# State-space input stage: softplus and time-step projection moved into the next chunk's in-projection

## The edit

It turns the loop of the chunks into straight code with one extra pass. In pass n the engines do the in-projection, the convolution and the SiLUs of chunk n, and the time-step projection, softplus and dt * xt of chunk n - 1; pass 4 holds only the second kind. Within a pass, softplus stands beside the eight x tiles, and the SiLUs stand beside the gate tiles. The convolution's running sum lives in PSUM, its last tap is written to xt in SBUF, and SiLU works in place there. Raw tiles live in a ring of four. Abs, Exp and Ln are each one instruction over four tiles (128x2048), and the softplus arithmetic on VectorE and GpSimd is done in pairs of tiles (128x1024). One subtraction per tile moves from VectorE to GpSimd, and the mask compares the exponential with a constant. The first copies and matmuls no longer wait for the projection's small weights; taps and biases are kept in a tile that held the router's weights and are loaded ahead of them. xt is stored once per chunk, dt and dt * xt once per pair.

```diff
-        scratch = sb("scratch", [P, 4, 4, CH], F32)
-        z, ex, lw, fix = (scratch[:, n] for n in range(4))
+        z, ex, lw, fix = (sb(n, [P, HALF, CH], F32) for n in ("z", "ex", "lw", "fix"))
+        u = fix
...
-        raw = sb("raw", [P, KI, CH + halo + 1], F32)
-        conv = sb("conv", [P, 2, CH], F32)
-        xt = sb("xt", [P, KI, CH], F32)
+        RING = 4
+        raw, tails = sb("raw", [P, RING, CH + halo + 1], F32), small[:, db_end:db_end + KI * halo].rearrange("p (m j) -> p m j", j=halo)
+        xt = sb("xt", [P, 2, KI, CH], F32)
...
+        conv = ps("conv", [P, CH], F32)
...
+        XPROJ_AT = KI + 2
...
+            def in_proj(n, m):
+                if m == 0:
+                    pe.wait_ge(xc_loaded[n % 2], 32 * (n // 2 + 1))
+                s = n * MT + m
+                if s >= 4:
+                    before, freed = divmod(s - 4, MT)
+                    wait(pe, raw_done, before * KI + min(freed + 1, KI))
+                    wait(pe, sg_done, before * KI + max(freed + 1 - KI, 0))
+                for q, (wa, xa) in enumerate(PRODUCTS):
+                    for k in range(KD):
+                        mm = nc.tensor.matmul(acc[:, s % 4], in_parts[wa][:, k, P * m:P * (m + 1)], xc[:, n % 2, xa, k, :],
+                                              start=(q == 0 and k == 0), stop=(q == 2 and k == KD - 1))
+                mm.then_inc(acc_ready, 1)
...
+            for n in range(NC + 1):
                 for m in range(MT):
+                    if n < NC:
+                        in_proj(n, m)
+                    if n:
+                        if m == 0:
+                            x_proj(n - 1, KI - 2)
+                            x_proj(n - 1, KI - 1)
+                        if m in (2, 3, 5, 6):
+                            first = {2: 0, 3: 2, 5: 4, 6: 6}[m]
+                            dt_proj(n - 1, first)
+                            dt_proj(n - 1, first + 1)
+                    if n < NC and m >= XPROJ_AT:
+                        x_proj(n, m - XPROJ_AT)
...
+            def copy_raw(n, m):
+                act.wait_ge(acc_ready, n * MT + m + 1)
+                act.wait_ge(halo_done, max(n * KI + m - RING + 2, 1))
+                wait(act, tail_kept, tails_kept(n * KI + m - RING))
+                nc.scalar.activation(raw[:, m % RING, halo:halo + CH], acc[:, m % 4], ACT.Copy).then_inc(raw_done, 1)
+            def project_out(n):
+                act.wait_ge(xproj_done, (n + 1) * KI)
+                nc.scalar.activation(ts[HI], ssm_ps[0:RANK, :], ACT.Copy).then_inc(ts_hi_done, 1)
+                wait(act, bc_stored, 16 * n)
+                nc.scalar.activation(bc, ssm_ps[RANK:SSM, :], ACT.Copy).then_inc(bc_done, 1)
+            def add_bias(n, m):
+                h, p = m // HALF, m % HALF // 2
+                act.wait_ge(dt_ready, n * KI + m + 1)
+                wait(act, dt_done, (n * 2 + h - 1) * 2 + p + 1)
+                nc.scalar.activation(z[:, m % HALF], dt_ps[:, m % 2], ACT.Identity, bias=db[:, m:m + 1]).then_inc(z_done, 1)
+            def magnitude(n, h):
+                act.wait_ge(z_done, n * KI + HALF * (h + 1))
+                wait(act, lost, (n * 2 + h) * 2)
+                wait(act, masked, (n * 2 + h) * 2)
+                nc.scalar.activation(ex[:, :, :], z[:, :, :], ACT.Abs).then_inc(abs_done, 1)
+            def exponential(n, h):
+                act.wait_ge(abs_done, n * 2 + h + 1)
+                nc.scalar.activation(ex[:, :, :], ex[:, :, :], ACT.Exp, scale=-1.0).then_inc(ex_done, 1)
+            def logarithm(n, h):
+                act.wait_ge(ex_done, n * 2 + h + 1)
+                wait(act, log_done, (n * 2 + h) * 2)
+                nc.scalar.activation(lw[:, :, :], ex[:, :, :], ACT.Ln, bias=one[:, 0:1]).then_inc(lw_done, 1)
+            def silu_gate(n, m):
+                act.wait_ge(acc_ready, n * MT + KI + m + 1)
+                wait(act, sg_stored[m % 2], 16 * (n * KI // 2 + m // 2))
+                nc.scalar.activation(sg[:, m % 2], acc[:, (KI + m) % 4], ACT.Silu).then_inc(sg_done, 1)
+            def silu_x(n, m):
+                act.wait_ge(conv_done, n * KI + m + 1)
+                nc.scalar.activation(xt[:, n % 2, m], xt[:, n % 2, m], ACT.Silu, bias=cb[:, m:m + 1]).then_inc(xt_done, 1)
+                act.wait_ge(xt_done, n * KI + m + 1)
+                wait(act, xproj_done, n * KI + m - 1)
+                nc.scalar.activation(xt_parts[HI][:, m % 2], xt[:, n % 2, m], ACT.Copy).then_inc(xt_hi_done, 1)
             act.wait_ge(one_set, 1)
+            for n in range(NC + 1):
+                x, before = n < NC, n > 0
+                if x:
+                    copy_raw(n, 0)
+                    copy_raw(n, 1)
+                if n == 0:
+                    act.wait_ge(xw_loaded, 16)
+                    nc.scalar.activation(xw[HI][:, :, :], xw_in[:, :, :], ACT.Copy).then_inc(small_hi_done, 1)
+                    act.wait_ge(dw_loaded, 16)
+                    nc.scalar.activation(dw[HI][:, :], dw_in[:, :], ACT.Copy).then_inc(small_hi_done, 1)
+                    act.wait_ge(taps_loaded, 48)
+                if before:
+                    project_out(n - 1)
+                if x:
+                    copy_raw(n, 2)
+                if before:
+                    add_bias(n - 1, 0)
+                    add_bias(n - 1, 1)
+                if x:
+                    copy_raw(n, 3)
+                if before:
+                    add_bias(n - 1, 2)
+                    add_bias(n - 1, 3)
+                    magnitude(n - 1, 0)
+                if x:
+                    copy_raw(n, 4)
+                if before:
+                    exponential(n - 1, 0)
+                if x:
+                    copy_raw(n, 5)
+                if before:
+                    logarithm(n - 1, 0)
+                    add_bias(n - 1, 4)
+                    add_bias(n - 1, 5)
+                if x:
+                    copy_raw(n, 6)
+                if before:
+                    add_bias(n - 1, 6)
+                    add_bias(n - 1, 7)
+                if x:
+                    copy_raw(n, 7)
+                if before:
+                    magnitude(n - 1, 1)
+                    exponential(n - 1, 1)
+                    logarithm(n - 1, 1)
+                if x:
+                    for m in range(KI):
+                        silu_gate(n, m)
+                        silu_x(n, m)
...
         @block.gpsimd
+            for n in range(NC):
+                for h in range(2):
+                    k = (n * 2 + h) * 2
+                    for p in range(2):
+                        pool.wait_ge(rounded, k + p + 1)
+                        nc.gpsimd.tensor_tensor(fix[:, pair(p)], ex[:, pair(p)], fix[:, pair(p)], ALU.subtract).then_inc(lost, 1)
+                    for p in range(2):
+                        pool.wait_ge(masked, k + p + 1)
+                        pool.wait_ge(lost, k + p + 1)
+                        nc.gpsimd.tensor_tensor(fix[:, pair(p)], lw[:, pair(p)], fix[:, pair(p)], ALU.add).then_inc(log_done, 1)
+                    for p in range(2):
+                        m = HALF * h + 2 * p
+                        pool.wait_ge(dt_done, k + p + 1)
+                        nc.gpsimd.tensor_tensor(u[:, pair(p)], dt[:, pair(p)], xt[:, n % 2, m:m + 2], ALU.mult).then_inc(u_done, 1)
...
+            def convolve(n, m):
+                dve.wait_ge(raw_done, n * KI + m + 1)
+                if n == 0 and m == 0:
+                    dve.wait_ge(taps_loaded, 48)
+                    dve.wait_ge(halo_done, 1)
+                if n >= 2:
+                    dve.wait_ge(xt_stored[n % 2], 16 * (n // 2))
+                    dve.wait_ge(u_done, ((n - 2) * KI + m) // 2 + 1)
+                c = (n * KI + m) * (TAPS - 1)
+                wait(dve, conv_done, n * KI + m)
+                nc.vector.tensor_scalar(conv[:, :], raw[:, m % RING, 0:CH], taps[:, m, 0:1], None, ALU.mult).then_inc(conv_step, 1)
                 for j in range(1, TAPS):
                     dve.wait_ge(conv_step, c + j)
+                    last = j == TAPS - 1
+                    nc.vector.scalar_tensor_tensor(xt[:, n % 2, m] if last else conv[:, :], raw[:, m % RING, j:j + CH],
+                                                   taps[:, m, j:j + 1], conv[:, :], ALU.mult, ALU.add
+                                                   ).then_inc(conv_done if last else conv_step, 1)
+                dve.wait_ge(conv_done, n * KI + m + 1)
+                if n % 2 == 0:
+                    nc.vector.tensor_copy(tails[:, m], raw[:, m % RING, CH:CH + halo]).then_inc(tail_kept, 1)
+                after, m_after = divmod(n * KI + m + RING, KI)
+                if after % 2:
+                    dve.wait_ge(tail_kept, tails_kept((after - 1) * KI + m_after))
+                    nc.vector.tensor_copy(raw[:, m % RING, 0:halo], tails[:, m_after]).then_inc(halo_done, 1)
                 else:
```

(147 more changed lines are left out.)

121 lines of the change are left out of this document (33 added, 88 removed).

## What the kernel has to compute

```python
xn = _layernorm(x, axis=-1)                                   # [2048 tokens, 512]
proj = jnp.einsum('bld,ed->ble', xn, in_proj_w)               # 512 -> 2 x 1024
x, gate = jnp.split(proj, 2, axis=-1)
xc = conv_general_dilated(x.T, conv_w, 4 taps, causal, per channel)
xt = jax.nn.silu(xc + conv_b)                                 # 1024 channels
ssm = jnp.einsum('bld,ed->ble', xt, x_proj_w)                 # 1024 -> 32 + 16 + 16
ts, Bm, Cm = jnp.split(ssm, [32, 48], axis=-1)
dt = jax.nn.softplus(jnp.einsum('blr,dr->bld', ts, dt_proj_w) + dt_proj_b)   # 32 -> 1024
# handed on to the scan stage: xt, silu(gate), dt, dt * xt, Bm, Cm
```

## The kernel as it stood

| | |
|---|---|
| median of 3 runs | 3076.33 us (3060.08 to 3078.1) |
| the profiled execution | 3045.01 us, span 3043.2 us, mean granted TensorE clock 0.89 |
| busy share of the span | PE 77%, DVE 71%, ACT 41%, POOL 55% |
| the input stage | first loads issued at 1591.2, first matmul at 1610.6, last store issued at 1976.4, first load of the next stage issued at 1979.6 |

### One profiled run, no edit

How to read it: one execution, slowest core, us unless ns; L and a number is a source line. 1 busy time by engine, 2 the same in 40 slices (tenths; PEclk the granted TensorE clock), 3 DMA queues, 4 the chain that set the end, 5 groups by cost and what they waited for, 6 DMA issues and landing times. The chain is left out here.

```text
span 3043.2 us, 40577 instructions
## 1 busy us (share of the span) xinstructions
PE 2348.5 (77%) x13163; PEld 1600.3 (53%) x13163; DVE 2159.2 (71%) x2750; ACT 1242.2 (41%) x2024; POOL 1683.1 (55%) x969
## 2 busy tenths in 40 slices
PE   6986999995999999986647766517867776785886
PEld 5763444444898888882225544305524543552553
DVE  5475777763566556654554665549999999999998
ACT  2110444443555455441215455525544444553443
POOL 0006720004777777757720333348887887887886
PEclk9995999997999999997778877759988997997999
DMA  6725456445888888869952332289877786986772
GB/s 244 241 107 131 98 120 171 106 137 168 272 265 264 267 263 263 267 207 295 326 192 84 139 115 99 99 202 246 220 188 212 215 220 168 231 228 166 230 199 73
DMA packets 321027, 588.81 MB, mean 193 GB/s; under 512 B 33089, under 2 KB 132689, under 8 KB 316290
## 3 DMA queue, kind: packets, MB, share of 16 engines
q1 hardware_dynamic: 290370, 516.57, 57.2%
q0 software_dynamic: 24672, 67.27, 7.7%
q10 hardware_dynamic: 5856, 3.41, 0.5%
HBM read 460.79 MB, written 126.22 MB: 193 GB/s over the span
## 5 line engine op out<-in xcount | busy, mean ns | idle before, releaser
L1851 POOL TENSOR_TENSOR scan_inp<-scan_ub,scan_bc 128x2048 f32<-128x2048 f32 x128 | 584.0, 4563 | 198.7 <-DVE scan_kept L1963 150.2
L1829 ACT ACTIVATE scan_decay<-scan_dtb,scan_a 128x512 f32<-128x512 f32 x512 | 351.8, 688 | 250.1 <-DVE scan_state L1963 189.7
L1883 PE MATMUL scan_ug_ps<-scan_xc,scan_tern_ug 128*128 128x256 f32 x2048 | 300.5, 304 | 133.7 <-DVE scan_h L1984 130.5
L1883 PEld LDWEIGHTS scan_ug_ps<-scan_xc,scan_tern_ug 128*128 128x128 f32 x2048 | 275.9, 206 | 200.2 <-issue 198.4
L992 POOL TENSOR_TENSOR moe_gu_lo<-moe_gu_in,moe_gu_hi 128x2048 fp32r<-128x2048 f32 x64 | 296.2, 4628 | 71.9 <-ACT moe_gu_hi L1073 71.3
L753 ACT ACTIVATE att_probs<-att_st_ps 128x1024 f32<-128x1024 f32 (+1 forms) x192 | 154.9, 811 | 302.3 <-PE att_st_ps L677 207.2
L1975 DVE TENSOR_TENSOR scan_out<-scan_state,scan_bc 128x512 f32<-128x512 f32 x384 | 257.5, 670 | 12.3 <-PE scan_y_ps L1912 11.1
L1963 DVE TENSOR_TENSOR_SCAN scan_state<-scan_decay,scan_inp 128x512 f32<-128x512 f32 x192 | 229.9, 1219 | 29.4 <-POOL scan_inp L1851 19.8
L1963 DVE TENSOR_TENSOR_SCAN scan_state<-scan_decay,scan_carry,scan_inp 128x512 f32<-128x512 f32 x192 | 241.6, 1280 | 8.9 <-ACT scan_decay L1829 6.0
L982 POOL COPY moe_index<-moe_tokens_of 128x2 uint32 (+1 forms) x64 | 72.5, 1132 | 303.9 <-DVE moe_tokens_of L1101 303.4
L780 DVE TENSOR_REDUCE att_top<-att_s_ps 128x1 f32<-128x512 f32 (+3 forms) x256 | 147.9, 590 | 121.0 <-PE att_s_ps L658 65.1
(11 more groups left out here) (232 smaller groups left out, 5527.6 us busy)
## 6 DMA issues: line engine op xcount, KB each, us to landing
scan_tern_ug<-tern SPq DMA_DIRECT2D x128, 512.0 KB, 7.6
moe_gu_in<-in_w_gate SPq DMA_DIRECT2D x64, 512.0 KB
moe_gu_in<-in_w_up SPq DMA_DIRECT2D x64, 512.0 KB
moe_d_in<-in_w_down SPq DMA_DIRECT2D x64, 512.0 KB, 3.8
y_rows<-moe_y SPq DMA_DIRECT2D x64, 512.0 KB, 5.5
scan_dtb<-m_dt SPq DMA_DIRECT2D x128, 256.0 KB, 6.2
scan_ub<-m_u SPq DMA_DIRECT2D x128, 256.0 KB, 9.2
scan_tern_down<-tern SPq DMA_DIRECT2D x128, 256.0 KB, 6.3
```

Of the source, the lines that this page charges most:

```text
L1829: nc.scalar.activation(decay[:, Q % 2], dtb[:, d % 2, j], ACT.Exp, scale=a_sb[:, CG * d + j, g:g + 1]).then_inc(decay_done, 1)
L1851: nc.gpsimd.tensor_tensor(inp[:, k % 2], ub[:, d % 2], bc[:, (n * SG + g) % BCS, 0, :].unsqueeze(1).broadcast_to([P, CG, CH]), ALU.mult).t ...
L1883: mm = nc.tensor.matmul(ug_ps[:, which], tern_ug[:, F % 4, which, P * k:P * (k + 1)], xc[:, part, k, SUB * sub:SUB * (sub + 1)], start=(k ...
```

## Forecast, written ahead of the run

Order, not a full engine, was taken to bound the input stage: passes of about 56, three of 66 and 45 make 299 us against 366; with 5 us at the start about 70 less, 3076 - 70 = 3006 us, range 2968 to 3042.

## Timing with the edit

Faster: a run takes 0.55% less time than it did.

The changed kernel took 3038.8 us in the median (3024.51 to 3050.94), the kernel before 3060.3 us in the same series (3046.14 to 3078.1). The ratio is 0.9945, with a 95% interval from 0.9923 to 0.9966: faster by half a per cent, about 17 us, where 70 us were forecast. (The two medians by themselves are 21.5 us apart; the text goes by the ratio and its interval.) The profiled execution of the changed kernel has a span of 3031.0 us, against 3043.2.

The account below looks back on a forecast made before the run.

Parts of the forecast that it names:

- a pass takes about 66 us: Input stage, each middle pass with softplus beside the next chunk's matmuls: about 66 us in place of 83, three of them counted.
- The first half of a pass: Input stage: eight convolutions of about 3 us, with rounding, mask and finish of one half of softplus, 30 to 33 us.
- The second half: Input stage, rest of each pass after ScalarE's merged functions between the halves: about 27 us of work.
- a stop of about 7: Between the halves of a pass, the full ring stops PE about 7 us during two merged ScalarE functions with table loads.
- The last pass, not overlapped with anything: End of the input stage, a last pass that overlaps nothing: about 45 us.
- The first pass: Start of the input stage, first pass of the new loop: about 56 us.
- The start: Before the first matmul, where PE stood 27.5 us: small weights no longer hold it back, counted as 5 us saved.
- 83 us per chunk: Input stage of the kernel before: a chunk takes 83 us, with no engine full.
- PE's waits for the bias reads: Input stage before the change: the serial time-step projection and softplus make PE wait 33.8 us over the four chunks.
- The rival, collisions with GpSimd: Input stage: VectorE's low-part subtractions wait out GpSimd operations; passes 85 us, last 70, time about 3090; slower by over 1%: 0.03.

## Afterwards

### Why the prediction was wrong

**The main cause.** The forecast was 3006 us, 70 us less than 3076; the measured gain was about 17 us (ratio 0.9945, 0.9923 to 0.9966). The step that failed is "a pass takes about 66 us": a pass took 82 us. From the first matmul to the last store the forecast had 299 us and the trace has 358.8; of the 59.8 us between them, 46.3 lie in the three middle passes (244.3 us, 1659.7 to 1904.0, in place of 198) and 12.7 in the last. Softplus did move beside the next chunk's in-projection, but PE (TensorE) still stopped twice per pass, 11.5 and 8.3 us, and each time came back at a granted clock of 0.50, with matmul records of 0.62 us instead of 0.39. The largest single cause shown is a shared buffer: the second half of softplus waited for the tiles of z, the biased projections, of the first half. With z in tiles of its own a period fell from 82 to 76 us.

That 3038.8 us lies inside the stated range is luck: the forecast started from a median of 3076.33 us for the kernel before, whose median beside the changed kernel was 3060.3. The range ended 34 us below its starting point, and neither 17 us nor the 21.5 us between the medians reaches that.

- **The first half of a pass, and the wait that was missed.** It was put at 30 to 33 us, for the convolutions and one half of softplus; from the first raw copy (ScalarE's copy of an x tile out of PSUM) to the last it took 41.8 (1743.2 to 1785.0). The bias of tiles 4 to 7 reuses the z tiles of tiles 0 to 3, which are free only behind the rounding, GpSimd's subtraction and addition (5.1 and 5.6 us for two pairs) and the finish (the last step of softplus, a maximum and an addition), which on VectorE stands behind the sixth convolution. ScalarE waited 10.3 us for it, PE 11.5. With z in tiles of its own for each half (and the finish's waits on the stores gone, which had cost nothing) the first half took 30.4 us, a period 76 in place of 82, and the kernel 3006.72 us (ratio 0.9852, 0.9829 to 0.9875). So the estimate of the work was right, and what failed is the wait, for which the sum had no term. It can be read from the diff, in the bias step's wait on the finish.
- **The second half, and the order on VectorE.** It was put at 34 us, a stop of about 7 behind ScalarE's functions and 27 of work; it took 40.2 (1785.0 to 1825.2). The stop of 8.3 us was foreseen, and 4.0 us of it are indeed ScalarE's. The rest is VectorE, which did the mask of the second half of softplus before the first low part that the x-projection needs, both slowed beside GpSimd. With the z wait gone this stop grew to 15.1 us although ScalarE's high part was ready at 1779: VectorE reached the low part at 1787, and the second half took 45.8 us. With three low parts put first as well it took 37.8, periods fell to 68.4, 68.4 and 65.1 us and the kernel to 2987.77 us (ratio 0.9769, 0.9730 to 0.9808), close to the 0.977 that had been forecast; 59.6 us of that show in the stage (385.5 to 325.9). So these two things together explain 37.7 us of the three periods (239.6 to 201.9), out of the 46.3 us by which the three passes missed their 198.
- **The order without separate z tiles.** With the SiLUs and low parts of three tiles put first, on ScalarE and VectorE, but z still shared, the stage fell by 1.8 us of 367.3. The stops are in series, so one taken away is partly found at the next.
- **VectorE's idle head.** In the first half of a pass, VectorE waits 6.8 us for the split of the x-projection's result, ahead of its first convolution. That wait costs nothing by itself: with it removed from the already improved kernel the time was 2989.3 against 2987.77 us, and 4.4 us of it came back ahead of the rounding.
- **The last pass, not overlapped with anything.** It was put at 45 us and took 57.7 (1904.0 to 1961.7), with the same z wait in it, 10.3 us, and masks and finishes of two pairs at about 4.5 us, where two pairs take 2.35 with GpSimd idle. Behind the last split of the x-projection's result it was 56.0 us, and 52.7 with z in tiles of its own; with the subtraction back on VectorE it was 51.6. The deeper pipeline costs 22.3 us at its two ends and so gives back most of the 29.5 us that the three periods save.
- **The first pass.** 56 us were forecast, 56.8 measured (1602.9 to 1659.7).
- **The start.** The 5 us expected were 10.8 in the trace (19.4 to 8.6 us from the first load to the first matmul). With the late start put back, the stage took 6.2 us more, so the term of 5 is near what reaches the end. That is a third of the stage's 18.2 us; over whole kernels it can't be told (ratio 0.9952, 0.9921 to 0.9984).
- **The kernel before.** It was read as 83 us per chunk from windows that were not cut at the same instruction of each chunk. The period was 88.7 to 91.4 us. The sum did not use it, as it compared 366 us of the whole stage. PE's waits for the bias reads, 33.8 us, were named as what softplus costs; larger were its waits ahead of the x-projections, 53.6 us, the place where the second stop of the changed kernel stands as well.
- **The rival, collisions with GpSimd.** The forecast named them as the way to a loss. They are there: three low parts of 0.69 us each took 6.2 us together, two masks of 1.2 us each 4.6. But with the subtraction given back to VectorE the periods stayed at 80.2, 80.9 and 77.0 us (81.8, 81.9 and 75.9 with the change) and the kernel at 3026.82 us (ratio 0.9920, 0.9896 to 0.9944), so as long as z was shared they did not set the pass. That move shortened the stage by 7.5 us, 4.3 of them behind the last split. It was not run with z in tiles of its own, where two masks took 6.64 us inside the stop of 15.1: how much of that stop is the order and how much the collision is not shown.

### What to carry to other kernels

When work of chunk n - 1 is laid beside chunk n, follow every buffer that its halves share, and every engine's program order, up to the point where the busiest engine waits for them; a small wait in the middle of an in-order stream holds up all that stands behind it, and the saving shows in full only when the stops in series are all gone. Count the filling and draining of the deeper pipeline too: with four chunks it took back 22.3 of 29.5 us. Cut windows at an instruction that recurs once per period before calling their length a period.

### What the runs showed of the hardware

- A VectorE operation with two inputs in SBUF is held up by GpSimd operations that run beside it: masks of 128x1024 took 1.22 us in the mean with GpSimd's subtraction gone and 2.08 with it, and single low parts up to 3 us against 0.69. The Trainium skill, "SBUF — State Buffer", section "Who interferes with whom", says that a VectorE instruction with two SBUF inputs contends with a GpSimd instruction that reads SBUF, and that the port pair which the two engines share is an exclusive lock; these rows agree. The profile shows the time as a longer instruction and not as a wait.
- A copy of three columns, which has one input, took 1.5 us beside GpSimd against 0.17.
- The convolution's taps, with one input in SBUF and one in PSUM, kept their 0.75 us while GpSimd ran. The same section of that page says that VectorE with at most one SBUF input, outside the two-port modes, does not contend; the trace of the taps agrees. The first tap paid for it: its multiply into PSUM took 0.75 us, where the one into SBUF had taken 0.48.
- GpSimd also lost: its 128x1024 operations took 2.33 us at the least and 3.0 to 3.4 where VectorE's alternated with them.
